# Key splits, normalisation statistics and semaphore clearing moved away from the boundary between layer 1 and layer 2 of a four-layer kernel

### Which function is being tuned?

```python
def _layernorm(x, axis=-1, eps=1e-05):
    m = jnp.mean(x, axis=axis, keepdims=True)
    v = jnp.var(x, axis=axis, keepdims=True)
    return (x - m) / jnp.sqrt(v + eps)
...
# shapes: x (2, 512, 256), ctx_1024 (2, 1024, 256), fside (2, 512, 1024)
# layer 1, feed-forward part: 64 routed experts of width 64 (8 taken per token)
# and 2 shared ones of width 512, added to x
# layer 2, attention part: q from the normalised x; k and v from ctx_1024;
# softmax of (q k^T + beta * fside) times a scale, times v, added to x
```

### Which lines change?

The splits of key tiles 3 to 7 move from behind GpSimd's last unit into periods 1 to 5 of the experts' stage, each behind the low part of that period's down weights. The layernorm statistics are no longer taken between the additions; VectorE takes all eight at the start of the projections' stage. The clearing of semaphores between the stages, and its barrier, are gone: those of the stages before are cleared by GpSimd at the start of the experts' stage (but for five that are still in use), and those of the experts' stage by GpSimd inside the projections' stage.

```diff
@@ l1_experts_phase, GpSimd
+                def split_key(n):
+                    return lambda pool: key_split(pool, g, n)
+
+                nc.clear_and_free_semaphores(g.retired)
                 split_up(0, 0)
                 pool.wait_ge(up_lo_done, 1)
                 router.on_gpsimd(pool)
-                periods(pool, period, {})
-                for n in range(3, KEY_TILES):
-                    key_split(pool, g, n)
+                periods(pool, period, {n - 2: split_key(n) for n in range(3, KEY_TILES)})
@@ l1_experts_phase, VectorE
                     dve.tensor_tensor(g.x[:, 2 * m:2 * m + 2, :], g.x[:, 2 * m:2 * m + 2, :],
                                       front[:, m, :].rearrange("p (j e) -> p j e", j=2), ALU.add).then_inc(added, 1)
-                    dve.wait_ge(added, m + 1)
-                    take_stats(dve, g, (2 * m, 2 * m + 1))
+                dve.wait_ge(added, TC // 2)
@@ l2_project_phase
+        stats_done = g.sem(f"stats_done_{tag}")
@@ l2_project_phase, VectorE
+                take_stats(dve, g, range(TC)).then_inc(stats_done, 1)
+                dve.wait_ge(stats_done, 1)
                 norm.moments(dve)
                 norm.invert(dve)
@@ four_layers
+        w2 = g.wqkv2
+        kept = [g.key_tile_done, g.key_raw_done, g.key_split_done, w2.loaded, w2.split_done]
+        g.retired = [s for s in used if s not in kept]
+        used.clear()
         with ExitStack() as turned:
             allocate_turned(nc, turned, g, "n3")
             l1_experts_phase(nc, g, d)
...
-        nc.clear_and_free_semaphores(used)
-        used.clear()
-        nc.all_engine_barrier()
+        g.retired = list(used)
```

### Where does the old version spend its time?

The page is one execution under the profiler, slowest core; times in us unless marked ns, Lnnn a source line. Parts: engine busy times, 40 slices in busy tenths (PEclk is TensorE's granted clock), DMA queues, the critical chain, the costliest instruction groups (busy, mean ns, idle before and its releaser), DMA issues. The chain is left out here.

```text
span 1505.9 us, 24593 instructions
## 1 busy us (share of the span) xinstructions
PE 1392.6 (92%) x8330; PEld 1113.3 (74%) x8330; DVE 890.2 (59%) x1708; ACT 688.2 (46%) x1118; POOL 378.8 (25%) x388
## 2 busy tenths in 40 slices
PE   5899999599999999999999899999978988997894
PEld 4544444488888888888888777888867876786783
DVE  6788886645555555545554843444455647655555
ACT  5266667243444344334433255555543344454431
POOL 2111224211222122212221322333340035633100
PEclk9799999789999999999999999999999969999996
DMA  7711210211111111111110013555532133433000
GB/s 246 240 33 35 75 44 19 74 38 62 42 42 49 56 42 42 53 51 42 42 61 8 15 42 77 140 146 143 139 91 96 57 107 106 133 104 100 24 1 28
DMA packets 66105, 110.95 MB, mean 74 GB/s; under 512 B 12635, under 2 KB 41821, under 8 KB 65149
## 3 DMA queue, kind: packets, MB, share of 16 engines
q1 hardware_dynamic: 64173, 105.03, 23.7%
q0 software_dynamic: 1872, 5.13, 0.9%
HBM read 91.00 MB, written 19.07 MB: 73 GB/s over the span
## 5 line engine op out<-in xcount | busy, mean ns | idle before, releaser
L1269 DVE TENSOR_TENSOR hidden_l<-silu_l,up_l 128x512 f32<-128x512 f32 x128 | 88.0, 688 | 219.8 <-ACT silu_l L1207 219.8
L1207 ACT ACTIVATE silu_l<-gate_l 128x512 f32<-128x512 f32 x128 | 76.6, 599 | 308.7 <-PE up_l L76 308.7
L834 DVE TENSOR_REDUCE maxima<-a_scores 128x1 f32<-128x512 f32 x256 | 164.4, 683 | 36.0 <-PE a_scores L787 33.9
L812 ACT ACTIVATE probs<-b_scores 128x1024 f32<-128x1024 f32 x128 | 131.1, 1024 | 69.0 <-PE b_scores L748 67.7
L1240 POOL TENSOR_TENSOR gu_lo_l<-gu_raw_l,gu_hi_l 128x1024 fp32r<-128x1024 f32 x31 | 74.4, 2398 | 298.6 <-ACT gu_hi_l L1199 298.6
L76 PE MATMUL out_l<-dn_hi_l,h_lo_l 128*128 128x256 f32 x512 | 144.9, 283 | 0.0
L75 PE MATMUL out_l<-dn_lo_l,h_hi_l 128*128 128x256 f32 x512 | 144.9, 283 | 0.0
L74 PE MATMUL out_l<-dn_hi_l,h_hi_l 128*128 128x256 f32 x512 | 144.7, 283 | 0.0
L1293 DVE SCALAR_TENSOR_TENSOR x_sb<-out_l,cw,x_sb 128x256 f32<-128x256 f32 x256 | 109.0, 478 | 22.4 <-PE out_l L76 18.1
L1275 DVE TENSOR_TENSOR h_lo_l<-hidden_l,h_hi_l 128x512 fp32r<-128x512 f32 x128 | 102.0, 797 | 3.2
L74 PE MATMUL gate_l<-xnT_hi_n,gu_hi_l 128*128 128x512 f32 x256 | 101.2, 395 | 2.2 <-DVE xnT_lo_n L191 2.2
(11 more groups left out here) (531 smaller groups left out, 3558.7 us busy)
## 6 DMA issues: line engine op xcount, KB each, us to landing
gu_raw_l<-w_units SPq DMA_DIRECT2D x32, 512.0 KB, 4.1
spread_l<-cw_rows SPq DMA_DIRECT2D x64, 256.0 KB, 3.8
dn_raw_l<-w_units SPq DMA_DIRECT2D x32, 256.0 KB, 2.6
k_stack<-k_stacks SPq DMA_DIRECT2D x8, 768.0 KB, 5.8
staged_l<-w_experts SPq DMA_DIRECT2D x24, 256.0 KB, 2.7
up_raw_l<-w SPq DMA_DIRECT2D x40, 128.5 KB, 3.4
dn_raw_l<-w SPq DMA_DIRECT2D x40, 128.0 KB, 2.0
phi_a<-fside SPq DMA_DIRECT2D x8, 512.0 KB, 3.2
```

Source lines behind the costliest of these rows:

```text
L812: act.activation(probs[u % 4][:, :, :], b_scores[:, u % 2, :, :], ACT.Exp, scale=SCALE).then_inc(exp_done, 1)
L834: dve.tensor_reduce(maxima[k // 16][:, i // 2, i % 2:i % 2 + 1], a_scores[:, (AU * r + k) % A_BANKS, :], X, ALU.max).then_inc(a_read, 1)
L1207: act.activation(silu[:, q % 2, :], gate[:, q % 2, :], ACT.Silu).then_inc(silu_done, 1)
L1269: dve.tensor_tensor(hidden[:, q % 2, :], silu[:, q % 2, :], up[:, q % 2, :], ALU.mult).then_inc(hidden_done, 1)
```

### How long did it take before?

| what | value |
|---|---|
| time, median of 3 runs | 1503.28 us (1502.14 to 1510.9) |
| profiled execution's own time | 1507.71 us |
| span of the profile | 1505.9 us |
| busy share TensorE / VectorE / ScalarE / GpSimd | 92% / 59% / 46% / 25% |
| granted clock of TensorE, mean | 0.953 |

### What did the forecast say?

TensorE waits 7.1 us at the boundary for VectorE, GpSimd and then barriers with clearing. An earlier next stage gains 5.3 us, late statistics give back 0.3: 1503.3 - 5.0 = 1498.3 us, range 1495.3 to 1501.3.

### Did it help?

Change in run time: -0.43%.

The changed kernel takes 1501.76 us (median of 20 runs, 1496.85 to 1507.91); the kernel before takes 1508.33 us (median of 20, 1502.14 to 1513.47). The ratio is 0.9957, 95% interval 0.9943 to 0.9971, a gain of 6.6 us with an interval of 4.4 to 8.6. The 1503.28 us of the kernel before is the median of the first three of these 20 runs; over all 20 the fastest and the slowest lie 11 us apart.

The account below looks back on a forecast made before the run.

Parts of the forecast that it names:

- the level that the gain was taken from: Time of the whole kernel before the change, taken as 1503.3 us, from which the 5.0 us gain was subtracted.
- The parallel ends: Before the projections' stage: VectorE ends at 1120.4, GpSimd at 1121.3, then barriers and clearing; start 1117.9 instead of 1123.2, 5.3 us gained.
- forecast about 1.7, as 2.0 less 0.3: Between the stages: 2.0 us until the next stage's first row, the barrier alone 0.3, so clearing semaphores about 1.7 us.
- The splits hide in the experts' periods: Periods 1 to 5: each 2.0 us split fits about 1.9 us of GpSimd idle time; up_lo ends about 1.8 us early.
- The statistics, forecast to give back 0.3 us: Start of the projections' stage: 3.0 us of statistics on VectorE delay xn to about 6.4 us, some 0.3 us lost.
- the clock, counted as nothing: Start of the projections' stage: less idling may leave TensorE at full clock instead of 0.50, but it then waits for xn; 0 us.
- The way to the other side: Splits push up_lo past TensorE's need, five times about 1.5 us, and statistics cost 3.0 us: 10.5 against 5.3, time 1508.5 us.

Follow-up runs that it names:

- the repetition: The changed kernel, unedited, timed a second time beside the kernel before: 1500.13 us (11 runs), ratio 0.9959 (0.994 to 0.9979).

### Why the mechanism was right and the forecast time was not

**The main cause of the gain.** Between the experts' stage and the projections' stage TensorE stood still 7.1 us, and stands still 1.7 us in the changed kernel. The distance at the boundary, counted from the start of GpSimd's last low part of an expert's weights (the last dn_lo) to the first matmul of the projections, was 12.88 us in the kernel before and 7.45 in the changed one, 7.44 in a second profile. The projections' stage took 22.37 and 22.26 us. That is 5.5 us, of 6.6 us measured at first (4.4 to 8.6) and 6.2 us in the repetition. The 5.4 us at the boundary add up from three kernels: moving the key splits alone gave 1.05 us (12.88 to 11.83), moving the statistics as well another 2.90 (to 8.93), and taking the clearing away the last 1.48 (to 7.45).

**The step that failed: the level that the gain was taken from.** The forecast was 1503.3 minus 5.0, 1498.3 us, with 1501.3 as its upper end; measured were 1501.76. The term that was mis-sized is the 1503.3, which measured 1508.33: the 1503.28 us were the median of three runs, 1502.14, 1503.28 and 1510.9, and over 20 runs the median is 5.0 us higher. The profiled execution, at 1507.71 us, was nearer. A range of 3 us each way had no room for an error of the level, in a kernel whose executions differed by 9 us within three. The gain was 1.6 us larger than the forecast 5.0 and hid as much of the error, which is luck: the traces explain 0.5 us of the 1.6, and the rest stays open. From 1508.33 us the same 5.0 would have given 1503.3, with the measured time inside its range.

**The parallel ends: right.** The step said that two engines end side by side there (VectorE, with additions and statistics, at 1120.4 us, and GpSimd, with the key splits, at 1121.3), and that the clearing follows them. With only the splits moved early the distance fell by 1.05 us. In the changed kernel, with the splits put back behind the last unit it rose from 7.45 to 11.38 us; with the statistics put back between the additions to 10.34. These two costs, 3.9 and 2.9 us, do not add: together with the clearing's 1.5 they would make 8.3 us, where the whole change gave 5.4. The later end alone counts. The clearing lies in series and adds its own part: put back, the distance is 8.93 us, so 1.5 us (forecast about 1.7, as 2.0 less 0.3; from the last end to the next stage's first row it was 1.9 us with the clearing and is 0.5 without). Inside the experts' stage, on GpSimd, it cost nothing: 237.3 us from the first normalised tile to the last dn_lo with it and without.

**The splits hide in the experts' periods: right.** From 900 us (902.9 us in the changed kernel) to the last dn_lo TensorE was busy without a gap, 210.39 us before and 210.42 after, at clock 1.00. The split that did most delayed the low part of the next up weights (up_lo) by 0.8 us, and that still ended 1.2 us before TensorE's tile that uses it.

**The statistics, forecast to give back 0.3 us, and the clock, counted as nothing: two terms that cancel.** The first four tiles of the normalised x were ready 6.3 us into the stage, as forecast (6.4, from 5.7 before); but the stage became 0.1 us shorter. TensorE, at full clock from its first matmul, had its first three tiles done early, then waited 0.9 us for x and took 1.41 us over the eight transposes that follow, where it took 1.03 before:

```profile
1126.16 1.41 PE L206 MATMUL turned_n<-ident_sb,xn_n 128*128 128x128 f32 x8 [0.89 <-DVE xn_n L156]
```
```profile
1129.15 1.03 PE L206 MATMUL turned_n<-ident_sb,xn_n 128*128 128x128 f32 x8
```

So the late statistics did make TensorE wait, and what the full clock saved covered it. No kernel had both early statistics and the full clock, so the size of each is read from these rows and not measured alone. With a slow start they were free: with the splits put back, and with the clearing put back, the statistics are late too, and TensorE did not wait for x.

**What the forecast did not have: a stop cut from 7.1 to 4.6 us gives half of its gain back.** It goes with the slow clock after the stop. The table has the stop of TensorE, how many of the matmuls after it were slow (0.41 us or more each, where the others take 0.28), and the length of the projections' stage, by one profile a row except the last:

| kernel | stop | slow matmuls | projections' stage |
|---|---|---|---|
| before | 7.13 us | 15 | 22.37 us |
| before, second profile | 7.12 us | 15 | 22.39 us |
| only the splits moved | 6.08 us | 20 | 22.90 us |
| changed, splits put back | 5.64 us | 23 | 23.12 us |
| changed, statistics put back | 4.59 us | 27 | 23.57 us |
| changed, clearing put back | 3.18 us | 15, after five fast ones | 22.34 us |
| changed, both profiles | 1.70 us | 0 | 22.26 us |

From 7.13 down to 4.59 us, a shorter stop was followed by more slow matmuls: the stop became 2.5 us shorter and the stage 1.2 us longer. The experiments show that the two go together, and not what sets the number. Only the whole change, with 1.7 us, kept the clock at 1.00. The Trainium skill, TensorE: Matmul & The Clock Gate, section "Part 1: The HAM clock gate", says that the throttled clock is the default, released by activity; the trace agrees, with 1.00 after 1.7 us of rest and 0.50 after 4.6.

**The way to the other side: no part of it came.** It wanted TensorE to wait for up_lo five times by 1.5 us, and the statistics to cost their 3.0 us. TensorE waited for up_lo not once, and the stage with the statistics in it became no longer.

**What stays open.** The time fell by about 1 us more than the 5.5 us of the traces, which is inside the interval. In three other kernels the excess is larger. With the splits put back, with the statistics put back and with the splits alone moved, the ratios give 3.9, 4.8 and 3.3 us where the traces have 0.8, 1.3 and 0.5 us up to the attention. For the first two the trace's figure lies outside the interval (0.9 to 6.8 and 2.7 to 7.1), for the third just inside (0.5 to 6.0). With the clearing put back they agree, 5.1 against 4.0. Part may be the level of the reference: the 35 runs of the kernel before beside them have a median of 1508.35 us and clock 0.9535, the next 21 have 1506.85 us and 0.9555. Whether a shorter stop at this boundary also brings a higher clock later on is not decided. The stretch from the attention to the end, unchanged code, took 360.3 and 353.4 us in two profiles of the kernel before and 358.7 and 355.2 in two of the changed one; with the splits alone moved 357.4, with the statistics put back 358.6, with the splits put back 361.4 and with the clearing put back, whose stop was the second shortest, 364.2. In these eight profiles it does not follow the stop.

### What carries over to other kernels?

At a stage boundary, list the end of each engine and what follows in series, and price a part of a change by the end that is left last: the splits alone bought 1.05 us of boundary, and 3.9 once the statistics and the clearing were gone. Work at the head of the next stage costs little as far as an engine there has slack before its first consumer: 2.7 us of statistics made this stage no longer. Look at the clock with which the next stage starts, too: here a stop cut from 7.1 to 4.6 us lost half of the gain in slow matmuls, and one cut to 1.7 us lost none. Before a range is given for a change of 5 us, look at how far the executions of the unchanged kernel lie apart; three runs that span 9 us fix its level to no better than several microseconds.

### What did the runs show of the hardware?

**Where the spread between executions sits.** Two profiles of the same kernel before, from the first row of the attention on: 360.3 and 353.4 us. The table of stretches of each, the same distance from that row (stretch, length, busy times, granted clock):

```profile
1145.64:1190.00 44.36, 40.46 (x237) 35.40 (x238) 27.09 (x37) 13.50 (x17) 0.00 (x0) 0.92 0.27 96
1190.00:1230.00 40.00, 30.35 (x164) 26.42 (x162) 21.79 (x47) 15.65 (x26) 8.32 (x9) 0.79 0.20 61
1230.00:1270.00 40.00, 36.52 (x201) 32.09 (x201) 24.11 (x74) 18.59 (x33) 19.08 (x16) 0.87 0.35 107
```
```profile
1146.12:1190.48 44.36, 40.93 (x253) 36.25 (x254) 27.71 (x39) 13.87 (x18) 0.00 (x0) 0.96 0.28 96
1190.48:1230.48 40.00, 30.38 (x181) 26.26 (x179) 22.23 (x48) 18.50 (x28) 10.95 (x11) 0.86 0.31 89
1230.48:1270.48 40.00, 35.38 (x192) 30.51 (x193) 27.10 (x78) 17.52 (x33) 19.86 (x17) 0.93 0.31 95
```

In the attention, where TensorE has waits, the clock falls at times, and not by the same amount in each execution: 0.92 and 0.96 over the first 44.36 us, with 237 matmuls done against 253. It is not always the same execution that is slower: over 40 us from 254 us on in this stretch, the first had 1.00 and the second 0.96. Fitting a line through the 35 runs of the kernel before, each with its mean granted clock, gives 1.06 us for each 0.001 of clock; the five kernels with 12 to 20 runs give 1.0 to 1.2. A fit shows that the two go together, not which causes which. The Trainium skill, TensorE: Matmul & The Clock Gate, section "Part 1: The HAM clock gate", says that the number of slow matmuls of one kernel varies from run to run. At the boundary studied here two profiles of the kernel before do not show it, with 15 slow matmuls each; in the attention the clock of the two differs, as above.

**Two outcomes where VectorE and GpSimd meet.** VectorE's eight operations that normalise x for the experts (xn_l) took 3.33 us, with the longest at 0.81 to 0.83 us, or 4.08 us, with the longest at 1.12, beside a median of 0.41 to 0.42 for one. GpSimd's up_lo beside them took 0.91 to 0.97 us in the first case and 0.73 in the second: in the first both are longer, in the second VectorE alone, and then the last dn_lo came some 0.5 us later after the first xn_l. Six profiles had the first outcome and two the second, with no relation to the edit. The Trainium skill, SBUF — State Buffer, section "Who interferes with whom", describes a port pair that the two engines share as an exclusive lock; the lengthening on either side agrees with that, and no run here separates it from another cause.
